# One output bias product replaced by a GpSimd sum, and the output product split around the update's first product, in a two-layer GNN kernel

**Profile.** One profiled execution on the slowest core, in us unless ns is written; L12 is line 12 of the kernel. 1 busy time (PEld: TensorE's weight loads), 2 busy tenths in 40 slices (PEclk: granted clock), 3 DMA queues, 4 the chain that ended last, 5 costly groups with the idle time before them and its releaser, 6 DMA issues.

```text
span 2318.6 us, 38028 instructions
## 1 busy us (share of the span) xinstructions
PE 2236.4 (96%) x11187; PEld 1453.8 (63%) x11187; DVE 1946.4 (84%) x7317; ACT 1612.5 (70%) x3093; POOL 1810.9 (78%) x1478
## 2 busy tenths in 40 slices
PE   5899999999999999999999999999989999999997
PEld 3566666666666666666666666666655555555554
DVE  7898899999999999999999999999876677676663
ACT  4787888888888888888888888888863333333332
POOL 6678778877878787887887888888647878888776
PEclk8999999999999999999999999999999999999999
DMA  5565555665665665555565465465454444444441
GB/s 166 130 168 141 164 157 159 170 167 146 181 169 138 175 167 146 169 165 159 158 171 169 142 182 169 139 177 165 114 166 141 132 133 132 137 137 127 134 140 58
DMA packets 185516, 351.17 MB, mean 151 GB/s; under 512 B 37785, under 2 KB 90791, under 8 KB 185310
## 3 DMA queue, kind: packets, MB, share of 16 engines
q1 hardware_dynamic: 131102, 245.61, 32.3%
q0 software_dynamic: 51744, 101.48, 20.4%
q10 hardware_dynamic: 2464, 1.64, 0.2%
HBM read 220.91 MB, written 129.25 MB: 151 GB/s over the span
## 4 chain that ended last, share of the span: by engine, by line
PE 79%; POOL 11%; issue 6%; DVE 2%; DMA 1%; ACT 1%; POOLq 0%; SPq 0%; ACTq 0%; DVEq 0%
PE psD L377 16%; PE psV L355 15%; PE psU L355 15%; PE psT L350 8%; PE psD L368 7%; POOL out L1016 4%; POOL room L1012 4%; PE psD L355 3%; PE psD L374 3%; PE psU L350 2%; PE psV L377 2%; PE psV L516 2%; PE psV L517 2%; PE psU L368 2%; POOL a_room L1012 1%
## 5 line engine op out<-in xcount | busy, mean ns | idle before, releaser
L569 ACT ACTIVATE room<-room,an_shift,an_rstd 128x128 f32<-128x128 f32 x1568 | 623.0, 483 | 8.9 <-DVE an_shift L746 6.3
L727 DVE BATCH_NORM_STATS2 an_stats<-room 128x6 f32<-128x128 f32 x2352 | 481.4, 277 | 6.7 <-DMA room<-x 3.3
L377 PE MATMUL psD<-W2bs,room 128*128 128x128 f32 x3136 | 402.1, 281 | 0.0
L377 PEld LDWEIGHTS psD<-W2bs,room 128*128 128x128 f32 x3136 | 364.8, 191 | 44.4 <-issue 44.4
L1012 POOL DMA_INDIRECT src_row<-row_map_scratch,srcc x196 | 289.4, 1476 | 59.7 <-issue 59.7
L1016 POOL DMA_INDIRECT row_map_scratch<-edge_row,rowidx x196 | 284.0, 1449 | 59.7 <-issue 56.4
L350 PEld LDWEIGHTS psT<-ident,room 128*128 128x128 f32 x1960 | 231.0, 142 | 149.3 <-issue 136.1
L1026 POOL TENSOR_TENSOR room<-room,free_b 128x1024 f32<-128x1024 f32 x98 | 231.9, 2366 | 112.7 <-issue 82.9
L350 PE MATMUL psT<-ident,room 128*128 128x128 f32 x1960 | 257.1, 275 | 22.7 <-ACT room L569 20.8
L559 ACT ACTIVATE room<-psT 128x1024 f32<-128x1024 f32 (+1 forms) x294 | 251.9, 875 | 10.8 <-PE psT L350 10.8
L1016 POOL DMA_INDIRECT out<-room,rowidx x196 | 206.3, 1052 | 58.2 <-issue 52.3
(11 more groups left out here) (127 smaller groups left out, 3927.0 us busy)
## 6 DMA issues: line engine op xcount, KB each, us to landing
room<-x SPq DMA_DIRECT2D x98, 512.0 KB, 4.1
room<-x POOLq DMA_DIRECT2D x98, 512.0 KB, 7.4
x_scratch<-room SPq DMA_DIRECT2D x98, 512.0 KB, 4.3
out<-room SPq DMA_DIRECT2D x98, 512.0 KB, 6.7
a_room<-edge_attr_T SPq DMA_DIRECT2D x49, 256.0 KB, 3.3
a_same<-same_scratch SPq DMA_DIRECT2D x49, 256.0 KB, 3.2
x_scratch<-a_room SPq DMA_DIRECT2D x49, 256.0 KB
room<-x_scratch SPq DMA_DIRECT2D x49, 256.0 KB, 3.6
```

What stands on the lines that cost most here:

```text
L377: last = pe.matmul(tile(ps, j), tile(part, j), weights[:, h, :], start=False, stop=(h == len(parts) - 1 and j == first + TILES - 1))
L569: last = act.activation(tile(dst, j), tile(src, j), func, bias=an.shift[r][:, c:c + 1], scale=an.rstd[r][:, c:c + 1])
L727: last = dve.bn_stats(norms.stats[b % 2][:, first + j, :], tile(src, j))
```

**Old kernel.**

| | before |
|---|---|
| time, median of 3 runs | 2323.06 us (2319.83 to 2323.99) |
| the profiled execution's own time / its span | 2320.45 us / 2318.6 us |
| granted PE clock, mean | 0.992 |
| busy over the span: PE, DVE, ACT, POOL | 96%, 84%, 70%, 78% |
| busy between 1000 and 1600 us: PE, DVE, ACT, POOL | 593.20, 553.68, 498.96, 487.14 us of 600 |
| chain that ended last | PE 79%, POOL 11%, issue 6%, DVE 2% |

**Reference program.**

```python
h = relu(layernorm(x))
x = x + L0(h)        # u = relu([h, agg] @ upd_W1 + b1); layernorm(h + u @ upd_W2 + b2) * gamma + beta
h = relu(layernorm(x))
x = x + L1(h)

def L1(x, edge_index, edge_attr, u, batch):
    h = concatenate([x[row], edge_attr], axis=1)
    h = relu(h @ W1a + b1a) @ W1b + b1b
    s = segment_sum(h, col); cnt = segment_sum(ones, col)
    agg = s / maximum(cnt, 1.0)[:, None]
    h2 = concatenate([x, agg, u[batch]], axis=1)
    return relu(h2 @ W2a + b2a) @ W2b + b2b
```

**Change tried.** In every odd pair, the second half of the output product is made without a bias product; GpSimd adds the bias row to the second half of the pair's x1 buffer instead (after x1 has been stored and normalised), and VectorE's output sum then reads that buffer. In even steps PE makes the second half of the output product after the update's first product, not before it, and VectorE makes the second half of the sum after the edge statistics. ScalarE evicts the update's first product between the two edge normalisations instead of after both.

```diff
@@ -170,7 +170,7 @@
         W = sems("folded", "pe dve rows_in")
         bias_in, bias_chain, bias_rows_in = map(sem, ("bias_in", "bias_chain", "bias_rows_in"))
         S = sems("batch", "stats link var sd norms")
-        N = sems("n", "xn hb hT_ps hT u_ps uT d_ps t z zb x1n h1T_ps h1T v0_ps v1_ps v0T v1T o_ps out")
+        N = sems("n", "xn hb hT_ps hT u_ps uT d_ps t z zb xb x1n h1T_ps h1T v0_ps v1_ps v0T v1T o_ps out")
         n_x_in, n_x1_in, n_x1_stored = (slot_sems(f"n_{w}", 4) for w in ("x_in", "x1_in", "x1_stored"))
         n_out_stored = slot_sems("n_out_stored", 2)
         A = sems("a", "xsn xdn sd_ps sdT m_ps mT sum u_ps uT o_ps t z zb new")
@@ -203,6 +203,10 @@
 
         def edge(e):
             return 0 <= e < EG
+
+        def bias_in_x1(p, half_):
+
+            return half_ == 1 and p % 2 == 1
 
         def node_rows(t, p):
             first = min(p * PAIR, n_nodes - PAIR)
@@ -378,6 +382,12 @@
                                          stop=(h == len(parts) - 1 and j == first + TILES - 1))
                 return last
 
+            def output_half(p, half_):
+                if bias_in_x1(p, half_):
+                    rows_product(psD, [n_v0T[p % 2], n_v1T[p % 2]], W2bs, TILES * half_, TILES).then_inc(N["o_ps"], 1)
+                else:
+                    biased_rows_product(psD, B2B, [n_v0T[p % 2], n_v1T[p % 2]], W2bs, TILES * half_).then_inc(N["o_ps"], 1)
+
             def fold_first():
                 pe.wait_ge(edge_w_in, 32)
                 pe.wait_ge(last_w_in, 32)
@@ -476,8 +486,9 @@
                         pe.wait_ge(N["t"], p + 3 + 1)
                     else:
                         pe.wait_ge(N["out"], p - 1 + 1)
-                    for half_ in range(2):
-                        biased_rows_product(psD, B2B, [n_v0T[p % 2], n_v1T[p % 2]], W2bs, TILES * half_).then_inc(N["o_ps"], 1)
+                    output_half(p, 0)
+                    if not even:
+                        output_half(p, 1)
                 p = s + 1
                 if pair(p):
                     pe.wait_ge(N["hT"], p + 1)
@@ -486,6 +497,9 @@
                     if p == 0:
                         pe.wait_ge(node_w_in, 32)
                     pair_product(psU, upd_W1s, 0, 0, n_hT[p % 2]).then_inc(N["u_ps"], 1)
+                p = s - 3
+                if pair(p) and even:
+                    output_half(p, 1)
                 if s == -1:
                     fold_first()
                 p = s - 2
@@ -679,15 +693,17 @@
                     if edge(e - 1):
                         act.wait_ge(A["sd_ps"], e - 1 + 1)
                     norm(2 * e - 1, XS, TILES, a_xsn, a_xs[e % 2]).then_inc(A["xsn"], 1)
-                    if edge(e - 2):
-                        act.wait_ge(A["t"], e - 2 + 1)
-                    norm(2 * e - 1, XD, TILES, a_xdn[e % 2], a_xd[e % 4]).then_inc(A["xdn"], 1)
                 p = s + 1
                 if pair(p):
                     act.wait_ge(N["u_ps"], p + 1)
                     if pair(p - 2):
                         act.wait_ge(N["d_ps"], p - 2 + 1)
                     relu(n_uT[p % 2][:, :], psU[:, :], col(UPD_B1)).then_inc(N["uT"], 1)
+                e = k
+                if even and edge(e):
+                    if edge(e - 2):
+                        act.wait_ge(A["t"], e - 2 + 1)
+                    norm(2 * e - 1, XD, TILES, a_xdn[e % 2], a_xd[e % 4]).then_inc(A["xdn"], 1)
                 p = s - 2
                 if pair(p):
                     act.wait_ge(N["h1T_ps"], p + 1)
@@ -787,6 +803,15 @@
                     dve.wait_ge(A["zb"], e)
                 dve.tensor_tensor(a_t[:, :], a_xdn[e % 2][:, :], o_ps, ALU.add).then_inc(A["t"], 1)
 
+            def output_sum(p, half_):
+                dve.wait_ge(N["o_ps"], 2 * p + half_ + 1)
+                if bias_in_x1(p, half_):
+                    dve.wait_ge(N["xb"], (p + 1) // 2)
+                part = slice(half_ * GROUP, (half_ + 1) * GROUP)
+                out_sum = dve.tensor_tensor(n_out[p % 2][:, part], psD[:, part], n_x1[p % 4][:, part], ALU.add)
+                if half_:
+                    out_sum.then_inc(N["out"], 1)
+
             d_ps = psU[:, GROUP:PAIR]
 
             def second(i):
@@ -929,17 +954,17 @@
                 if pair(p):
                     if pair(p - 2):
                         dve.wait_ge(n_out_stored[p % 2], landed(p - 2, 2))
-                    for half_ in range(2):
-                        dve.wait_ge(N["o_ps"], 2 * p + half_ + 1)
-                        part = slice(half_ * GROUP, (half_ + 1) * GROUP)
-                        last_out = dve.tensor_tensor(n_out[p % 2][:, part], psD[:, part], n_x1[p % 4][:, part], ALU.add)
-                    last_out.then_inc(N["out"], 1)
+                    output_sum(p, 0)
+                    if even or not edge(k + 1):
+                        output_sum(p, 1)
                 e = k + 1
                 if not even and edge(e):
                     dve.wait_ge(a_xs_in[e % 2], landed(e, 2, TILES))
                     stats(an, s, XS, TILES, a_xs[e % 2])
                     dve.wait_ge(a_xd_in[e % 4], landed(e, 4, TILES))
                     last = stats(an, s, XD, TILES, a_xd[e % 4])
+                    if pair(s - 4):
+                        output_sum(s - 4, 1)
                 p = s - 2
                 if pair(p) and s <= TAIL:
                     dve.wait_ge(n_x1_in[p % 4], landed(p, 4))
@@ -1048,6 +1073,11 @@
                         pool.wait_ge(free_in, 16)
                     pool.wait_ge(N["hT_ps"], p + 1)
                     add_row(n_xn[p % 2], upd_b2_b, PAIR_TILES).then_inc(N["hb"], 1)
+                p = s - 3
+                if pair(p) and bias_in_x1(p, 1):
+                    pool.wait_ge(n_x1_stored[p % 4], landed(p, 4))
+                    pool.wait_ge(N["x1n"], p + 1)
+                    add_row(n_x1[p % 4][:, GROUP:PAIR], b2b_b, TILES).then_inc(N["xb"], 1)
                 e = k - 2
                 if not even and edge(e) and e < LAST - 1:
                     add_edge_x(e)
```

**Estimate beforehand.** TensorE was taken to bound the first stage, with ScalarE's and VectorE's chains limiting its 0.7 us gain to 0.4 us a period; 0.4 x 48 = 19 us gave 2304 us, range 2291 to 2317.

**Effect.** The kernel needs nearly the same time, 0.25% more.

| | before | after |
|---|---|---|
| time, median (18 runs each) | 2321.46 us | 2326.41 us |
| ratio of the times, 95% interval | | 1.0025 (1.0019 to 1.0032) |
| span of the profiled execution | 2318.6 us | 2323.4 us |
| POOL busy, 400 to 1600 us | 963.42 us | 1027.67 us |
| PE busy, 400 to 1600 us | 1186.78 us | 1178.50 us |

The kernel is slower by 5 us, a quarter of a per cent, where 19 us less were forecast. One of the 18 runs after took 10,738 us, in the slow state, and the ratio leaves it out. TensorE has 49 bias products less to do, and is yet not done earlier. One period lasted 34.2 us before. After the change it lasts 34.3 us up to about 900 us and 34.1 us from there on, read from the starts of the edge transposes (the transposes of edge rows into psU, once in a period).

The account below looks back on a forecast made before the run.

Parts of the forecast that it names:

- one wait of 0.38 us: TensorE before the edge transposes, once a period, until ScalarE finishes the update's eviction; the change should end it.
- The chains of ScalarE and VectorE: In the first stage, ScalarE's and VectorE's work ahead of the update's second product: gain limited to 0.4 us a period.
- TensorE alone: First stage: 0.3 us from the bias product plus the 0.38 us wait, 0.7 us a period; 2290 us if all kept.
- ScalarE's part: Second edge normalisation ends at 1039.56, four transposes wait for it; update's second product starts at about 1040.14: 0.43 us gained.
- VectorE's part: Output sum's second half, behind edge statistics, must end before the update's second product: start about 1040.05, gain 0.4 to 0.5 us.
- the removed bias product: One TensorE product less per period, 0.39 us, overlapping what follows, so worth about 0.3 us.
- The step that failed: GpSimd's new sum, half of 2.36 us, fits into its 1.59 us of idle, though barely in a shorter period.
- if its work slips behind other waits: GpSimd in the first stage: the gain would be less than about 19 us; no size given.
- GpSimd's cycle as the limit: GpSimd's work sets the first stage's period at 33.8 us; gain still about 19 us.
- The strongest way to slower: GpSimd's edge gathers start 1.2 us later, delaying edge statistics and output sum; TensorE held 0.5 us a period, 2347 us; slower 0.06.

**Why the prediction was wrong.**

**The main cause.** The change has two parts, and they undo each other. The new order alone, with all bias products kept and no sum on GpSimd, took 2298.15 us, 23 us less than before (ratio 0.9899). The GpSimd sum takes that back: the changed kernel took 2326.41 us, 5 us more than before, and the same kernel with only that sum left out took 2299.12 us. So a sum of 1.28 us, once in a period of 34 us, costs 27 us in 49 periods. This is shown by the runs. It costs so much only beside the new order: with the old order, and the sum in place of the bias product, the kernel took 2324.47 us, 3 us more than before.

**What bounds the kernel.** It was said that TensorE bounds the first stage, with one wait of 0.38 us in a period of 34.2 us, before the edge rows' transposes. That was right, and so was the cure: with the new order, all bias products and no sum, that wait is no longer listed and the period is 33.7 us.

**The chains of ScalarE and VectorE.** It was forecast that they stop the gain at 0.4 us a period, where TensorE alone would gain 0.7. With the sum left out, the gain was 0.5 to 0.6 us (33.6 to 33.7 us against 34.2), the time 2299 us against 2304 forecast. ScalarE's part was right, a little too strict in size: TensorE does wait for it there. Of VectorE's part little is seen, since without the sum no wait of TensorE for VectorE's output sum is listed from 400 to 1600 us, and with all bias products kept 1.9 us. It also means that the removed bias product was worth nothing: with it and without it the kernel took 2298 and 2299 us, since TensorE, once rid of it, waits for ScalarE's second edge normalisation (9.6 us in 36 times from 400 to 1600 us).

**The step that failed.** It was the sentence that GpSimd's sum, half of 2.36 us, fits into 1.59 us of idle time. The size was right (1.28 us), the reckoning was not. The idle time stood in front of the sum of the update's bias, and the new sum was put behind that one, ahead of the gathers of the next step: four of x rows and four map gathers (indirect transfers by which GpSimd fetches source row numbers). It moved these later against VectorE. In the kernel before, VectorE's affine held up the last of a step's four map gathers (mostly 2.6 or 3.7 us, not 0.95), and the bias sum came next. Now it holds the second of four, and two gathers of 1.25 us stand behind it, ahead of the sum that VectorE's addition needs. VectorE's 1.2 us of waiting for TensorE at that addition became a wait for GpSimd (81.4 us in 68 times; 1.8 us in 2 for TensorE). Read from the trace of the kernel after, this closes a loop: VectorE's addition starts at 1013.16, its scan ends at 1025.19, the held gather at 1025.95, two gathers at 1028.44 and the sum some 2.4 us later, the next addition starts at 1030.93, and by the same way through the next step the one after at 1047.26. That is 34.10 us, the measured period, and no term of it is TensorE's. The runs bear it out by the place of the held gather: as the last of four before, as the third of four with the old order and the sum (VectorE's addition waited for TensorE, 77.3 us), as the second of four in the changed kernel (it waited for GpSimd). The prediction did say that the gain is less "if its work slips behind other waits", but gave that no place and no price. The warning signs were in the trace before: records of 2.6 and 3.7 us among equals of 0.95. The prediction counted them as work and did not ask what they wait for.

**Was GpSimd full?** The prediction allowed for GpSimd's cycle as the limit at 34.2 - 1.6 + 1.2 = 33.8 us. That counts the held time as work. When the bias sum was moved between the map gathers, no gather was held and GpSimd needed 29.3 us for a period of 37.5. With the held time of the changed kernel, 1.6 + 3.0 us above the usual 0.95, it comes to 33.9 of 34.1 us. So GpSimd is occupied all the time, but only because it is held, and what it is held by is VectorE. That the loop, and nothing beside it, sets 34.1 us is read from the trace, not shown by a run: the two kernels that took the wait away (the bias sum moved between map gathers, 2479 us, and between x gathers, 2386 us) both ran that sum against VectorE's operations. For the first the loss can be counted: 2.3 us a period more for VectorE's affine, and 1.6 us more for a TensorE product that ran, after a wait of 2.08 us, at a granted clock of 0.52. Taken off the 37.5 us, this leaves an estimate of 33.6 us, as without the sum. For the second it was not counted.

**The strongest way to slower.** It was thought that late edge gathers hold the edge statistics. The trace after shows 1.1 us of such waits in 1,200 us. The cause was GpSimd all the same, by another buffer.

**The rest of the 5 us.** By the starts of the edge transposes, the two profiled executions are even in the first stage. The changed kernel wins 3.5 us in the first four periods and loses 4.4 in the next two, up to about 250 us (39.1 and 39.4 us against 36.9 and 37.2; map scatters are held for up to 7 us there, in both kernels). The 42 periods behind take 1437.4 against 1437.5 us. The last edge transposes start at 1690.6 against 1690.0 us, so 4 of the 4.8 us by which the spans differ arise behind them: the second stage's first rows are scattered at 1777.5 against 1771.0 us. The sum at the end of the last pair was suspected, since it delays the second stage's first gather by 8.8 us; with that one sum taken out the first gather came at 1722.3 us, the first scatter yet at 1775.4, and the kernel took 2325 us, which can't be told from 2326. What delays the start of the second stage stays open.

**What to carry to other kernels.**

Idle time of an engine is worth something only at its own place in the order. Work put in elsewhere shifts all that follows against the other engines, so ask which instruction behind it another engine waits for, and what it will now meet. Here a record of three or four times the usual length was a wait that had no line of its own; find what such a record ends with before you count it as work. A new wait of TensorE can cost more than its length: here a product behind a wait of 2.08 us ran at the lower clock and took 1.6 us more. Where a change has a part that frees the bottleneck and a part that pays for it, run each alone: here the free part held the whole gain.

**What the runs showed of the hardware.**

A gather or scatter that GpSimd issues is held while VectorE runs certain operations. In the changed kernel, from 400 us to the end of the first stage, the 74 indirect transfers issued under the second operation of the node affine (mult, add, two SBUF inputs) took 2.55 to 4.21 us, the 111 under its first operation (subtract, mult, also two SBUF inputs, same shape and length) 0.94 to 1.09 us. The hold ended 0.8 to 0.9 us after that operation, or 0.8 us after the scan when one followed without a gap. The operation alone does not decide: 37 transfers ran beside the second operation of the edge affine (the same mult, add on four 128x128 tiles) and took 0.94 to 0.98 us, and in the kernel before 8 of 66 under the node affine's second took 0.98 us. What decides is open; being in place is not it.

The other way round, a GpSimd sum holds VectorE: eight operations of 2.19 us together took 4.51 us beside a sum of 2.36 us, and a 0.20 us one took 1.26. The Trainium skill, page "SBUF — State Buffer", section "SBUF: two separate sides", says that VectorE and GpSimd share a pair of ports under an exclusive lock, held for the whole instruction by whoever starts first, also for VectorE operations with two SBUF inputs when GpSimd's reads SBUF. The sums agree with it (4.51 - 2.19 = 2.32 us is nearly a whole sum). The gathers are not explained by it: of operations with two SBUF inputs, one held them and others did not.

In the kernel with the sum between the map gathers, TensorE's granted clock fell once in each period from 400 us on. In the period looked at, it was 0.52 after a wait of 2.08 us, and sixteen matmuls of 128x128 took 3.56 us, against 1.95 us at 1.0.
